# Ring places read eight at a time, 16-bit routing tables in one program with the expert blocks, and a low-rank stage that starts with two additions pending

**Profiler page.** How to read it: one execution, slowest core, us unless ns; L and a number is a source line. 1 busy time by engine, 2 the same in 40 slices (tenths; PEclk the granted TensorE clock), 3 DMA queues, 4 the chain that set the end, 5 groups by cost and what they waited for, 6 DMA issues and landing times. The chain is left out here.

```text
span 1651.3 us, 31004 instructions
## 1 busy us (share of the span) xinstructions
PE 1493.1 (90%) x10597; PEld 1307.0 (79%) x10597; DVE 928.6 (56%) x1777; ACT 670.3 (41%) x1391; POOL 655.4 (40%) x487
## 2 busy tenths in 40 slices
PE   5899999996999999997559999899998999999987
PEld 4799999995999989997537777787875788777776
DVE  5544444442888885344766666666665322266635
ACT  3355555555566663332123333333332211133354
POOL 3444445554777771101244544454542300022123
PEclk9899999997999999998569999999997799999979
DMA  6243334445544441002622444444326100021001
GB/s 217 72 132 110 122 130 141 141 156 207 199 154 154 154 154 39 2 1 79 246 80 47 122 123 125 120 89 87 56 47 155 30 1 0 9 72 36 1 8 45
DMA packets 99909, 159.53 MB, mean 97 GB/s; under 512 B 20722, under 2 KB 70435, under 8 KB 98735
## 3 DMA queue, kind: packets, MB, share of 16 engines
q1 hardware_dynamic: 86126, 138.65, 24.4%
q0 software_dynamic: 13632, 18.91, 7.0%
HBM read 116.40 MB, written 41.13 MB: 95 GB/s over the span
## 5 line engine op out<-in xcount | busy, mean ns | idle before, releaser
L1422 POOL DMA_INDIRECT m_sums<-x_y,m_ids x71 | 117.1, 1649 | 184.9 <-DVE x_weight L1498 79.4
L727 PE MATMUL bank<-ring,x_hi 128*128 x284 | 126.6, 446 | 16.6 <-issue 10.9
L916 DVE TENSOR_TENSOR hl<-hf,hh 128x256 fp32r<-128x256 f32 x152 | 125.8, 828 | 0.2
L1438 ACT ACTIVATE x_hi<-bank 128x256 fp32r<-128x256 f32 x71 | 27.3, 385 | 237.8 <-PE bank L1375 237.8
L950 DVE TENSOR_TENSOR hf<-bank,ge 128x256 f32<-128x256 f32 x152 | 63.9, 420 | 105.9 <-ACT ge L892 104.2
L892 ACT ACTIVATE ge<-bank 128x256 f32<-128x256 f32 x152 | 58.4, 384 | 152.2 <-PE bank L729 152.1
L382 POOL TENSOR_TENSOR e_lo<-e_raw,e_hi 128x512 fp32r<-128x512 f32 x48 | 60.5, 1283 | 145.3 <-ACT e_hi L602 145.3
L729 PE MATMUL bank<-ring,x_lo 128*128 x284 | 113.1, 398 | 0.0
L728 PE MATMUL bank<-ring,x_hi 128*128 x284 | 112.5, 396 | 0.0
L360 POOL TENSOR_TENSOR qk<-rc,rs 128x512 f32<-128x512 f32 x64 | 81.2, 1279 | 68.9 <-DVE rs L667 67.7
L727 PE MATMUL bank<-xgh,w0h 128*128 128x256 f32 x304 | 87.7, 289 | 20.7 <-DVE xgl L963 13.3
(11 more groups left out here) (379 smaller groups left out, 4599.7 us busy)
## 6 DMA issues: line engine op xcount, KB each, us to landing
ring<-m_split SPq DMA_DIRECT2D x8, 3072.0 KB, 10.9
m_split<-e_hi SPq DMA_DIRECT2D x48, 256.0 KB, 3.4
m_split<-e_lo SPq DMA_DIRECT2D x48, 256.0 KB, 3.8
w0s<-in_c_Wi SPq DMA_DIRECT2D x11, 1024.0 KB, 6.9
w1s<-in_c_Wi SPq DMA_DIRECT2D x11, 1024.0 KB, 7.0
w2s<-in_c_Wo SPq DMA_DIRECT2D x11, 1024.0 KB, 5.5
wsub<-in_c_wT SPq DMA_DIRECT2D x32, 256.0 KB, 3.3
e_raw<-in_m_guT SPq DMA_DIRECT2D x32, 256.0 KB, 4.5
```

The costliest lines, as they stand in the source:

```text
L727: pe.matmul(out, w[0], x[0], start=start, stop=False)
L916: dve.tensor_tensor(hl[m % LAG][:, :], hf[m % 2][:, :], hh[m % LAG][:, :].bitcast(F32), ALU.subtract).then_inc(b_hl, 1)
L1422: pool.indirect_dma_start(scr[3], bass.IndirectOffsetOnAxis(ap=ids[:, b:b + 1], axis=0), y[b % YB][:, :], None, bounds_check=N + P - 1, co ...
L1438: act.activation(xh[b % 2][:, :, :], banks[4][:, 0:D].rearrange("p (k n) -> p k n", k=KT), ACT.Copy).then_inc(x_xh, 1)
```

**Old kernel.**

| | before |
|---|---|
| time, median of 3 (lowest to highest) | 1648.11 us (1647.44 to 1653.09) |
| profiled execution: its own time, its span | 1653.13 us, 1651.3 us |
| granted TensorE clock, mean | 0.944 of full speed |
| busy: PE, DVE, ACT, POOL | 1493.1, 928.6, 670.3, 655.4 us |
| first instruction of `route` on DVE | 804.54 us |
| expert matmuls, first start to last end | 850.62 to 1252.97 us |
| two weight halves in a gate/up product, start to start | 0.22 to 0.23 us (starts at 1051.61, 1051.83, 1052.06) |
| last additions before the end, starts | 1242.32, 1247.08, 1252.16 us |
| last sum of the down bias on DVE (L1530) ends | 1264.95 us |
| first transpose of the sums in `lora_ffn` on PE | 1265.27 us |

**Task.**

```python
# L0_ffn: 8 experts, each token goes to the 4 with the largest logits
logits = x @ router_weight.T + router_bias
topk_logits, topk_idx = jax.lax.top_k(logits, TOP_K)
topk_w = jax.nn.softmax(topk_logits.astype(jnp.float32), axis=-1)
...
act = (up + 1.0) * gate * jax.nn.sigmoid(SWIGLU_ALPHA * gate)
out = jnp.einsum('nei,edi->ned', act, down_proj) + down_proj_bias
y = jnp.einsum('ned,ne->nd', out, combine.astype(out.dtype))
# L1_cond: low-rank feed-forward
hidden_i = jnp.einsum('bsd,fd->bsf', x, wi)
hidden_i += ALPHA * jnp.einsum('bsr,fr->bsf', jnp.einsum('bsd,rd->bsr', x, common_wi_a), common_wi_b)
hidden_i += _expert_lora(x, expert_ids, experts_wi_a, experts_wi_b)
hidden_i = jax.nn.relu(hidden_i)
```

**Patch.** The routing tables' operands become bfloat16, with pairs of tiles innermost; the ranking becomes a tree of additions in bfloat16; GpSimd's product for the tables moves to VectorE. `route` returns the five engines' programs, which `experts` calls at the head of its own, so that the barrier between them is gone. TensorE and VectorE load the ring place and the expert of eight blocks at once (`places`); the wait for an expert's weights moves from TensorE to ScalarE, which reads the expert of each block. A ring place is refilled after one block fewer. The last two additions go from `experts` to the head of `lora_ffn` on GpSimd, and so does the load of the sums; there the folding into `wi` is put ahead of the sums' transposes.

```diff
+LATE = 2
...
-        hf, lf = (sb(n, [P, TOP_K, PAIRS]) for n in ("m_hf", "m_lf"))
...
-        L = [sb(f"m_lowhot{k}", [P, PAIRS, P], BF16) for k in range(2)]
-        H = [sb(f"m_blockhot{k}", [P, PAIRS, NBK]) for k in range(2)]
-        R = [sb(f"m_blockval{k}", [P, PAIRS, 2, NBK], BF16) for k in range(2)]
+        hf, lf = (sb(n, [P, TOP_K, PAIRS], BF16) for n in ("m_hf", "m_lf"))
+        L = [sb(f"m_lowhot{k}", [P, PAIRS // 2, P, 2], BF16) for k in range(2)]
+        H = [sb(f"m_blockhot{k}", [P, PAIRS // 2, NBK, 2], BF16) for k in range(2)]
+        R = [sb(f"m_blockval{k}", [P, 2, PAIRS // 2, NBK, 2], BF16) for k in range(2)]
...
+                    mm = pe.matmul(banks[2][:, 0:2 * NBK], L[k % 2][:, t // 2, :, t % 2], R[k % 2][:, :, t // 2, :, t % 2],
+                                   start=k == 0 and t == 0, stop=k == TOP_K - 1 and t == PAIRS - 1)
...
-            @block.gpsimd
-            def _(pool):
-                pool.memset(ones[:, :], 1.0).then_inc(r_c, 1)
-                for k in range(TOP_K):
-                    pool.wait_ge(r_hot, k + 1)
-                    wait(pool, r_tab, k - 1)
-                    pool.tensor_tensor(R[k % 2][:, :, 1, :], H[k % 2][:, :, :], bcast(late[:, :], 2, NBK),
...
-                for k in range(TOP_K):
-                    wait(dve, r_row, k - 1)
-                    wait(dve, r_tile, k - 1)
-                    dve.tensor_tensor(H[k % 2][:, :, :], bcast(hf[:, k, :], 2, NBK), bcast(blk, 1, PAIRS),
-                                      ALU.is_equal).then_inc(r_hot, 1)
-                    wait(dve, r_tab, k - 1)
-                    dve.tensor_tensor(L[k % 2][:, :, :], bcast(lf[:, k, :], 2, P), bcast(low, 1, PAIRS),
-                                      ALU.is_equal).then_inc(r_low, 1)
-                    if k == 0:
...
+        def run_pool(pool):
+            pool.memset(ones[:, :], 1.0).then_inc(r_c, 1)
+            for k in range(4):
+                pool.wait_ge(g_out[k], 16 * (PAIRS // 8))
+            pool.wait_ge(m_cb, 16)
+            pool.wait_ge(r_done, 1)
...
+            then(dve.tensor_tensor(over[:, :, :, :], bcast(lg[:, :, :], 2, EM), bcast(lg[:, :, :], 3, EM), ALU.is_gt))
+            then(dve.tensor_tensor(over[:, :, :, :], over[:, :, :, :], bcast(tri[:, :, :], 1, PAIRS), ALU.mult))
+            src = [over, over]
+            for q, w, l in zip((4, 2, 1), won, lost):
+                dve.tensor_tensor(w[:, :, :, :], src[0][:, :, 0:q, :], src[0][:, :, q:2 * q, :], ALU.add)
+                then(dve.tensor_tensor(l[:, :, :, :], src[1][:, :, :, 0:q], src[1][:, :, :, q:2 * q], ALU.add))
+                src = [w, l]
+            then(dve.tensor_tensor(diff[:, :, :], lost[2][:, :, :, 0], won[2][:, :, 0, :], ALU.subtract))
+            then(dve.tensor_tensor(rank[:, :, :], diff[:, :, :], bcast(num[:, 0:EM], 1, PAIRS), ALU.add))
+            dve.tensor_scalar(selb[:, :, :], rank[:, :, :], float(TOP_K), None, ALU.is_lt).then_inc(r_sel, 1)
+            dve.tensor_scalar(sel[:, :, :], rank[:, :, :], float(TOP_K), None, ALU.is_lt)
...
+            for k in range(TOP_K):
+                wait(dve, r_row, k - 1)
+                dve.tensor_tensor(H[k % 2][:, :, :, :], bcast(hf[:, k, :].rearrange("p (t u) -> p t u", u=2), 2, NBK), blkx[:, :, :, :],
+                                  ALU.is_equal).then_inc(r_hot, 1)
+                wait(dve, r_tab, k - 1)
+                dve.tensor_tensor(L[k % 2][:, :, :, :], bcast(lf[:, k, :].rearrange("p (t u) -> p t u", u=2), 2, P), lowx[:, :, :, :],
+                                  ALU.is_equal).then_inc(r_low, 1)
+                dve.wait_ge(r_hot, k + 1)
+                dve.tensor_tensor(R[k % 2][:, 1, :, :, :], H[k % 2][:, :, :, :], bcast(late[:, :].rearrange("p (t u) -> p t u", u=2), 2, NBK),
+                                  ALU.mult).then_inc(r_tile, 1)
+                if k == 0:
...
+            dve.wait_ge(r_tab, TOP_K)
+            then(dve.tensor_scalar(empty[:, :], banks[2][:, NBK:2 * NBK], 0.0, cols[:, 0:1], ALU.is_equal, ALU.mult))
+            then(dve.scalar_tensor_tensor(idf[:, :], banks[2][:, NBK:2 * NBK], float(P), empty[:, :], ALU.mult, ALU.add))
+            dve.scalar_tensor_tensor(ids[:, :], banks[2][:, 0:NBK], float(N), idf[:, :], ALU.add, ALU.add).then_inc(r_done, 1)
+            then(dve.tensor_tensor(past[:, :, :], bcast(cum[0:1, :], 1, NBK), bcast(blk[0:1, :], 2, EM), ALU.is_le))
+            then(dve.tensor_reduce(num_of[:, :], past[:, :, 0:EM - 1], AX.X, ALU.add))
+            then(dve.tensor_tensor(past[:, :, 0:EM - 1], past[:, :, 0:EM - 1], bcast(delta[0:1, 0:EM - 1], 1, NBK), ALU.mult))
+            then(dve.tensor_reduce(ps[:, :], past[:, :, 0:EM - 1], AX.X, ALU.add))
+            dve.tensor_scalar(after[:, :], num_of[:, :], 1.0, None, ALU.add)
+            dve.tensor_copy(slot_of[:, :], ps[:, :])
+            dve.tensor_copy(end[:, :], cum[0:1, :]).then_inc(r_done, 1)
+
+        return run_sp, run_pe, run_pool, run_act, run_dve, r_done, r_wt
...
+def add_rows(pool, scr, ids, y, x_y, x_z, b):
+
+    pool.wait_ge(x_y, b + 1)
+    wait(pool, x_z, 16 * b)
+    pool.indirect_dma_start(scr[3], bass.IndirectOffsetOnAxis(ap=ids[:, b:b + 1], axis=0), y[b % YB][:, :], None,
+                            bounds_check=N + P - 1, compute_op=ALU.add).then_inc(x_z, 16)
...
+def places(nc, table, b, engine, low, high):
+
+    n = min(GROUP, NBK - b)
+    _, values = nc.values_load_multi_w_load_instructions(
+        table[0:1, b:b + n], engines=[engine], min_val=low, max_val=high,
+        skip_runtime_bounds_check_because="the table is counted from the expert blocks on the chip and stays in its range")
+    return {b + k: v for k, v in enumerate(values)}
+
...
             @block.tensor
             def _(pe):
-                def expert_of(b):
-                    return (pe.value_load(after[0:1, b:b + 1], min_val=1, max_val=EM),
-                            pe.value_load(slot_of[0:1, b:b + 1], min_val=0, max_val=RING - 1))
+                run_pe(pe)
...
+                pe.wait_ge(r_done, 2)
+                pe.wait_ge(r_wt, NTB)
+                def places_of(b):
+                    return places(nc, slot_of, b, mybir.EngineType.PE, 0, RING - 1)
 
                 def gate_up(b):
-                    ready, at = block_of[b]
+                    at = place_of[b]
                     pe.wait_ge(x_xl, b + 1)
                     wait(pe, x_up, b - 1)
-                    pe.wait_ge(x_ready, ready)
                     for r in range(2):
-                        if r == 1 and on(b + 1):
-                            block_of[b + 1] = expert_of(b + 1)
                         bank = banks[2 * (b % 2) + r]
                         for k in range(KT):
                             w = [ring[:, bass.ds(at, 1), part, (2 * k + r) * IM:(2 * k + r + 1) * IM].rearrange("p s n -> p (s n)")
                                  for part in range(2)]
                             mm = mm3(pe, bank[:, :], [x[b % 2][:, k, :] for x in (xh, xl)], w, k == 0, k == KT - 1)
...
             @block.gpsimd
             def _(pool):
+                run_pool(pool)
...
                     if on(i + 3):
                         gather(i + 3)
-                    if on(i - 2):
-                        add(i - 2)
+                    if 0 <= i - 2 < NBK - LATE:
+                        add_rows(pool, scr, ids, y, x_y, x_z, i - 2)
...
             def _(dve):
-                def bias_of(b):
-                    return dve.value_load(after[0:1, b:b + 1], min_val=1, max_val=EM) - 1
-
+                run_dve(dve)
...
+                def expert_hot():
+                    dve.tensor_tensor(pastx[:, :, :], bcast(cum[:, :], 1, NBK), bcast(consts[0][:, 0:NBK], 2, EM), ALU.is_le).then_inc(x_past, 1)
+                    dve.wait_ge(x_past, 1)
+                    dve.tensor_tensor(hot[:, :, 1:EM], pastx[:, :, 0:EM - 1], pastx[:, :, 1:EM], ALU.subtract)
+                    dve.tensor_scalar(hot[:, :, 0:1], pastx[:, :, 0:1], -1.0, 1.0, ALU.mult, ALU.add).then_inc(x_past, 1)
+                    dve.wait_ge(x_past, 2)
+
                 for i in range(-1, NBK + 1):
                     if on(i):
-                        e = bias_of(i)
+                        if i % GROUP == 0:
+                            next_of = places(nc, after, i, mybir.EngineType.DVE, 1, EM)
+                        e = next_of[i] - 1
                         gate_biased(i, e)
                         up_biased(i, e)
                     if on(i + 1):
                         rows_lo(i + 1)
+                    if i == -1:
...
+                sp.wait_ge(x_z, 16 * NBK)
+                for t in range(NTB):
+                    sp.dma_start(acc[:, 4 * t:4 * t + 4, :],
+                                 scr[3][t * TB:(t + 1) * TB, :].rearrange("(t p) d -> p t d", p=P)).then_inc(z_in[t], 16)
...
+                pe.wait_ge(l_small, 64)
+                folded(range(FW))
...
-                pe.wait_ge(l_wl, 1)
+                folded(range(FW, FW + FO))
+
...
```

(147 more changed lines are left out.)

236 lines of the change are left out of this document (72 added, 164 removed).

**Forecast.** The prediction took three stretches lying one behind another, so their gains and losses add: 14 us from the tables plus 18 from the blocks minus 2 at the end, 30 us, giving 1618 us, range 1604 to 1632.

**Outcome.** Change in run time: -1.2%.

The changed kernel took 1628.49 us, the median of 4 runs (1626.06 to 1631.65); the kernel before took 1647.78 us beside it (1647.22 to 1653.09). The ratio is 0.9877, with a 95% interval of 0.9856 to 0.9897: faster by about 20 us, or 1.2%.

A forecast was written before the change was run, and what follows sets the result against it.

The forecast's parts named there:

- 14 us gained in the routing tables: From first block comparison to row numbers: four faster rounds save some 11 us, rank tree and removed barrier 1 to 4.
- 18 in the expert blocks: Expert blocks: fewer TensorE register loads save up to 25 us, cut to 18 because GpSimd's chain is close behind.
- 2 lost at the end: After the last bias sum: sums arrive some 10 us later, weight folding moves ahead of them, 2 us lost.
- the gap of two register loads: Middle of each block: matmuls around TensorE's loads start 0.58 us apart instead of 0.23; 0.35 us lost, 71 times, 25 us.
- The fifth that loading eight places at once was to leave: Expert blocks: loading eights on TensorE leaves perhaps a fifth of the 25 us lost at register loads.
- GpSimd's chain of additions and gathers: Expert blocks: GpSimd's chain takes 5.0 us against a 5.4 us block and stretches with each load of the ring.
- The rounds: Routing tables: four rounds of some 5.3 us or more fall to about 2.5 us each, if 16-bit work halves the time.
- the two late additions: Behind the barrier after the last bias sum: serial at 4.8 us, they bring the sums some 10 us later.

**Why the prediction was right, and where it was wrong.**

The forecast was 1618 us, with 1604 to 1632 as its range, and 30 us gained; 1628.49 us were measured, and about 20 us gained. The direction and the range held, and the centre was 10 us too low. It added up three terms: 14 us gained in the routing tables, 18 in the expert blocks, 2 lost at the end. The two traces have 8.9, 17.6 and, from the bias sums to the end, 3.3 us lost.

**The main cause: TensorE's register loads left the blocks.** The forecast put the gap of two register loads in the middle of each block's products at 0.35 us, 71 times. With these loads put back into the changed kernel, together with TensorE's wait for the expert's weights, a block took 5.38 us instead of 4.94, and the kernel 1639.72 us, a ratio to the kernel before of 0.9939 instead of 0.9877: 10 us, half of the gain. The trace puts the loss at the loads, and the gap was undersized. The next start was late by 0.35 us, and the product behind it was followed after 0.34 us instead of 0.23: 0.46 us together, and the block's loss was 0.465 us, 5.405 to 4.94. The fifth that loading eight places at once was to leave is not seen: the blocks that follow a load are as long as the others (4.93 and 4.95 us at the eighth and sixteenth).

**The blocks gained 17.6 us, forecast 18: two errors cancelled, and that is luck.** 70 distances from block to block, each shorter by 0.465 us, are 33 us. About 15 of them were lost again: the distances over the median sum to 11 us before (389.5 less 70 times 5.405) and to 26 us after (371.9 less 70 times 4.94). The forecast named the cause, GpSimd's chain of additions and gathers that stretches whenever one of the three places for expert weights is loaded anew, but gave its size no row. Without these five reloads, so that experts 3 to 7 used the weights of others, the kernel took 1606.46 us and the distances fell by 24.6 us. The first reload cost nothing, the other four some 6 us each. At one of them TensorE was ready for a block's rows 4.3 us after GpSimd had issued their gather, and got them 7.8 us after. TensorE stood for 3.4 us and was then granted 0.68 of its full clock. Ahead of the first reload the gathers had run 9.2 us ahead of their use. In the changed kernel this lead did not grow back; in the kernel before it did after the first reload, by some 0.8 us a block.

The Trainium skill, in "DMA: Bandwidth & Descriptors", section "Issuing engines are not separate DMA queues", says that transfers started by different engines run on the same 16 DMA engines and interleave. This trace agrees: the reload is SyncE's, and the gather that took 7.8 us beside it GpSimd's.

**The step that failed: 14 us from the tables.** The rounds, in which VectorE makes the three products for the tables, came out as forecast, 2.46 us against 2.5, and the row numbers were written 15.7 us sooner from the start of `route`. Only 8.9 us reached the first expert product. The forecast let the gather follow the row numbers, and overlooked that it must also wait for the store of the combine weights, which lay behind 6 MB of loads of expert weights on SyncE's queue: row numbers written at 828.1, store landed at 835.1, gather at 836.2 us. With the second of those loads moved behind the fourth block, the gather started at 828.47 us, 1.0 us after the row numbers. Yet the kernel took 1627.52 us, a ratio of 0.9871 against 0.9877: the blocks then took 8.6 us longer, 1.6 beside the moved load and some 6 at the reload after it. With the tables' products back on 32-bit operands the row numbers came 9.8 us later, but the gather only 2.8 us; the kernel took 1631.34 us, a ratio of 0.9896, whose interval overlaps that of the whole change. So 16 bits brought some 3 us to the gather, and the time does not contradict it. Of the 8.9 us, 6.2 stood in that kernel too. They belong to what it still has: the ranking tree, which brought the first comparison 1.7 us nearer to the start of `route`, the product moved to VectorE, the row numbers written ahead of the other tables, and the one program. The last three were not taken apart.

On the rate itself, the Trainium skill, in "VectorE: DVE Perf Modes", section "What auto-detection actually checks", says that an operation of two tensors runs at twice the rate if every tensor is 16-bit with step 1 or -1. This case agrees: a comparison that writes 2,048 elements took 1.22 us with 16-bit inputs and 2.28 us with 32-bit ones.

**The end: 2 us of loss forecast, 5.8 lost and 2.5 gained.** The forecast let the two late additions bring the sums some 10 us later and the folding of the weights, moved ahead of them, take up most of that. The load of the sums started 12.5 us after the last bias sum, where it had been 4.5 us ahead of it. That is 17 us, not 10. The additions also started 7.9 us apart, not 4.8. Up to the first low-rank product 2.9 us were lost, but not by the mechanism of the forecast: with all additions back in the blocks' program the load started at 1238.73 us instead of 1248.05, and the first low-rank product at 1261.53 instead of 1261.36 us; the kernel took 1626.15 us, ratio 0.9861, no measurable difference. There TensorE no longer waits 5.6 us for the sums, but it waits 2.0 us for VectorE and does the second folding at half clock, 7.19 instead of 3.72 us. In both kernels it first waits for its own small weights (4.4 and 5.2 us), which the transposes no longer cover because the folding now stands ahead of them. What the late additions alone cost up to this product stays open. A further 2.9 us go behind that product, about 2 of them in one wait for GpSimd's split of a later weight (4.36 us, before 2.06). With all additions back in the blocks' program this wait was 1.87 us, so it goes with the late additions in the traces, though the whole kernel's time is not clear of its noise. The bias sums were 2.5 us shorter, 9.5 against 12.0 us; TensorE's 16 products there took 8.83 instead of 11.32 us, at a granted clock of 0.80 instead of 0.62; with TensorE's loads put back they took 11.6 us at 0.61. So this is the clock of a moment, and not something that the change does to the sums.

**Left open.** With TensorE's loads put back, the blocks were as slow as before (5.38 and 5.405 us) and the 70 distances still 7.0 us shorter, with fewer waits for gathered rows (3.1 against 7.2 us). Whether that is the refill one block earlier or the way the reloads happen to fall was not run.

**What to carry to other kernels.**

Register loads in the middle of a stream of products cost more here than their own gap: count start to start across the gap and across the product behind it, and multiply by the repetitions. When the engine that sets the pace is made faster, look at once for the transfer whose length does not shrink with it, and at how far the small transfers run ahead of their use; here the stalls at the reloads grew by 15 us and took back almost half of what the blocks gained. And before a shorter preparation is booked as gained time, list everything that its first consumer waits for, stores on a shared queue included.

**What the runs showed that was not expected.**

A store of 64 KB took 16.5 us to land behind two loads of 3 MB on the same issuing queue, 8.6 us with one of them moved away, and landed at about the same time in both kernels (834.4 and 835.1 us) although it was issued 5 us sooner. A load of 3 MB moved out of the way gave back 7 to 8 us at the head of the blocks, and the blocks then lost 8.6 us, most of it not beside that load but at the next one.
